# Casting u after the V matrix, and storing the output from SyncE's queue, in a state-space block with two layer norms

## The chip, the cores and the metric

The kernel runs on the 8 cores of one Trainium2 chip. Each core works on its own 2048 rows of the input; the weights are the same for all, and the cores don't talk to each other. The metric is the device time of the slowest core, in microseconds (us).

A core has TensorE (matrix products), VectorE, ScalarE and GpSimd for the elementwise work, and SyncE, which here only issues transfers. SyncE, ScalarE and GpSimd each have a DMA queue of their own; all three are served by the same 16 DMA engines. An engine works its instructions off in program order, and a DMA that has to wait for a semaphore holds up everything that its engine has after it.

## The reference

```python
def reference(...):
    x = L0_attn_u                                   # (8, 2048, 4096) float32
    x = _layernorm(x + _L0_attn_ref(x, ...), axis=-1)
    x = _layernorm(x + _L0_ffn_ref(x, ...), axis=-1)
    return x

def _L0_attn_ref(u, ...):
    ...                                             # K: a filter of 4096 taps from the state-space parameters
    y = jnp.fft.irfft(jnp.fft.rfft(u, n=n) * jnp.fft.rfft(K, n=n), n=n)[..., :L]
    return y + D[0] * u

def _L0_ffn_ref(x, ...):
    s_head = jax.nn.relu(S_top * alpha + beta)
    W_head = U_top * s_head[None, :] @ Vh_top       # rank 64
    W_tail = U_tail * S_tail[None, :] @ Vh_tail     # rank 4032
    delta = Bm * jax.nn.relu(D)[None, :] @ R @ Vh_tail_r   # rank 4
    W_eff = W_head + W_tail + delta
    return jnp.einsum('bsi,oi->bso', x, W_eff) + bias
```

The first half is a causal convolution of each row with a filter of 4096 taps, the second a dense layer of 4096 to 4096 whose weight is a product of two 4096 x 4096 factors.

## The kernel before

**Order.** `build` collects operations with `A(engine, ...)`, each with the keys it reads and writes. `Prog.schedule` turns the keys into semaphore waits. Within one engine the operations run in exactly the order in which they were added; nothing is reordered. Each DMA queue uses 8 semaphores in turn, so a DMA also waits for the eighth one before it on its queue.

**Preparation.** GpSimd's queue first loads the small inputs and constants, then issues the casts from float32 to bfloat16, DRAM to DRAM: four quarters of u into `u_tm` (L266, 512 rows of 4096 each), four column blocks of Vtail and Vtop into `VhPad` (L284, L286, 4096 rows of 1024), four of Utail and Utop into `UPad` (L293, L296). SyncE's queue holds, in this order: the 32 transposes of row block 0 from `u_tm` into `sA` (`u_transposes(0)`, L307); for each of 32 panels of `VhPad` a transpose into one of four SBUF slots (L319) and four stores into the tiled copy `VT` (L327), in groups of four panels; the same for `UPad` and `UT` with two slots, in groups of two. Meanwhile the other engines compute the filter and its Toeplitz blocks `sG`.

**Main loop.** Four row blocks (`rb`) of 512 rows. For each:
- convolution: for b = 0 to 31, b+1 matmuls into a PSUM bank (L669), an eviction by VectorE into `sB` (L675), the square on ScalarE (L678), and from b = 16 on, after block b's matmuls, two matmuls that sum values and squares (L656, L660);
- layer norm 1: statistics, then GpSimd (L715) and VectorE (L718) write the normalised block back into `sA`;
- T1: for 32 panels of `VT`, loaded from ScalarE's queue (L724), 32 matmuls each (L731), eviction into `sB` (L736);
- T2: for 32 panels of `UT`, loaded from SyncE's queue (L761), 32 matmuls each (L769), eviction into `sXq` (L778), stored into `X2S` from ScalarE's queue (L782), squares on ScalarE (L786), sums (L751, L755);
- SyncE issues the transposes of the next block's u (L307);
- layer norm 2: for each of four groups `g_` of 128 rows, SyncE transposes them out of `X2S` (L822) into `sXin` or `sHB`, in turn; GpSimd normalises two halves into `sYout[0]` and `sYout[1]` (L829), and ScalarE's queue stores each half to `OUT` (L835).

The lines that the change touches are L261 to L267, the block of the u casts, and L835, the output store.

Of the kernel before, what the change touches and what calls it, by code (L numbers as in the profile page):

```python
# [13 lines left out]
D = 4096  # L14
# [107 lines left out]
def build(rows):  # L122
# [9 lines left out]
    IN = {}  # L132
# [14 lines left out]
    u_tm = nc.dram_tensor("u_tm", [rows * D], BF16)  # L147
# [86 lines left out]
    A = P.add  # L234
# [25 lines left out]
            continue  # L260
        ld1(cbuf[n][:], IN[n][:, :], "c_" + n)  # L261

    nq = 4 if rows % 4 == 0 and rows >= 512 else 1
    RQ = rows // nq
    for k in range(nq):
        A("gpsimd", lambda g, k=k: [g.dma_start(  # L266
            out=bass.AP(u_tm, k * RQ * D, [[D, RQ], [1, D]]),  # L267
            in_=IN["u"][k * RQ:(k + 1) * RQ, :])],
          writes=(f"u_tm{k}",), ndma=1, tag=f"castu{k}")

    A("gpsimd", lambda g: [g.dma_start(out=sVr4b[:], in_=IN["Vr4"][:, :])],
      writes=("sVr4b",), ndma=1, tag="vr4b")
    A("scalar", lambda s: [
        s.dma_start(out=bass.AP(sUr32f, q * 32, [[128, 128], [4, 8], [1, 4]]),
                    in_=bass.AP(IN["Ur"], q * 8 * 512, [[4, 128], [512, 8], [1, 4]]))
        for q in range(4)],
      writes=("sUr32f",), ndma=4, tag="ur32f")
# [3 lines left out]
    for k in range(4):  # L281
        c0, c1 = 1024 * k, 1024 * (k + 1)
        A("gpsimd", lambda g, c0=c0, c1=c1: [
            g.dma_start(out=bass.AP(VhPad, c0, [[D, 4032], [1, 1024]]),  # L284
                        in_=bass.AP(IN["Vtail"], c0, [[D, 4032], [1, 1024]])),
            g.dma_start(out=bass.AP(VhPad, 4032 * D + c0, [[D, 64], [1, 1024]]),  # L286
                        in_=bass.AP(IN["Vtop"], c0, [[D, 64], [1, 1024]])),
        ], writes=(f"VhPad{k}",), ndma=2, tag=f"castVh{k}")
    for k in range(4):
        c0 = 1024 * k  # L290
        tw = 1024 if k < 3 else 4032 - 3072
        def _ucast(g, c0=c0, tw=tw, k=k):
            out = [g.dma_start(out=bass.AP(UPad, c0, [[D, D], [1, tw]]),  # L293
                               in_=bass.AP(IN["Utail"], c0, [[4032, D], [1, tw]]))]
            if k == 3:
                out.append(g.dma_start(out=bass.AP(UPad, 4032, [[D, D], [1, 64]]),  # L296
                                       in_=bass.AP(IN["Utop"], 0, [[64, D], [1, 64]])))
            return out
        A("gpsimd", _ucast, writes=(f"UPad{k}",), ndma=(2 if k == 3 else 1),
          tag=f"castU{k}")  # L300

    def u_transposes(rb):
        q0 = (rb * RB) // RQ
        q1 = ((rb + 1) * RB - 1) // RQ
        ukeys = tuple(f"u_tm{k}" for k in range(q0, q1 + 1))
        for ic in range(NCH):
            A("sync", lambda s, ic=ic, rb=rb: [s.dma_start(  # L307
                out=chA(ic),
                in_=bass.AP(u_tm, rb * RB * D + ic * 128, [[D, RB], [1, 128]]),
                transpose=True)],  # L310
              reads=ukeys, writes=(f"A{ic}",), ndma=1, tag=f"utr{rb}_{ic}")
# [166 lines left out]
    for k in range(8):  # L478
        A("scalar", lambda s, k=k: [s.dma_start(out=sRows32[k:k + 1, 0:64],
                                                in_=vv8[0:1, k * 64:(k + 1) * 64])],  # L480
# [17 lines left out]
    def dve(fn, reads, writes, tag=""):  # L498
# [81 lines left out]
                                       in_=zrow[:])],  # L580
      reads=("zrow",), writes=("Kpad",), ndma=1, tag="kpad0")
    A("scalar", lambda s: [s.dma_start(out=bass.AP(Kpad, 128, [[32, 128], [1, 32]]),
                                       in_=sKm[:])],
# [13 lines left out]
                                       in_=bass.AP(IN["bias"], 0, [[128, 32], [1, 128]]))],  # L597
# [30 lines left out]
    for h2 in range(2):  # L628
        A("scalar", lambda s, h2=h2: [
            s.dma_start(out=bass.AP(sHF, g * 1024, [[2048, 128], [128, 8], [1, 128]]),  # L630
                        in_=bass.AP(Kpad, 1 + (16 * h2 + 8 * g) * 128,
                                    [[1, 128], [128, 8], [1, 128]]))
# [20 lines left out]
    for rb in range(n_rb):  # L653
# [10 lines left out]
        for b in range(NCH):  # L664
            pk = b % 3
            def conv_mm(t, b=b, pk=pk):
# [7 lines left out]
              writes=(PSK[pk],), tag=f"conv{rb}_{b}")  # L674
# [47 lines left out]
        for rc in range(NCH):  # L722
            slot = rc % 2
            A("scalar", lambda s, rc=rc, slot=slot: [s.dma_start(  # L724
                out=sPan[slot][:], in_=bass.AP(VT, rc * D * 128, [[4096, 128], [1, 4096]]))],
              reads=tuple(f"VT{i}" for i in range(NCH)),
              writes=(f"pan{slot}",), ndma=1, tag=f"t1p{rb}_{rc}")
            pk = rc % 3
            for ic in range(NCH):
# [5 lines left out]
                  writes=(PSK[pk],), tag=f"t1mm{rb}_{rc}_{ic}")  # L735
# [3 lines left out]
        def td_mm(t):  # L739
# [6 lines left out]
          writes=("PS4",), tag=f"tdmm{rb}")  # L746
# [12 lines left out]
        for oc in range(NCH):  # L759
            slot = oc % 2  # L760
            A("sync", lambda s, oc=oc, slot=slot: [s.dma_start(  # L761
                out=sPan[slot][:], in_=bass.AP(UT, oc * D * 128, [[4096, 128], [1, 4096]]))],
              reads=tuple(f"UT{i}" for i in range(NCH)),
              writes=(f"pan{slot}",), ndma=1, tag=f"t2p{rb}_{oc}")
            pk = oc % 3
            def t2_mm(t, oc=oc, slot=slot, pk=pk):
# [10 lines left out]
              writes=(PSK[pk],), tag=f"t2mm{rb}_{oc}")  # L777
# [5 lines left out]
                out=bass.AP(X2S, oc * 128 * rows + rb * RB, [[rows, 128], [1, RB]]),  # L783
                in_=sXq[oc % 4][:, 0:RB])],
# [36 lines left out]
        for g_ in range(NG):  # L821
            A("sync", lambda s, g_=g_, rb=rb, xs=g_ % 2: [s.dma_start(  # L822
                out=(sXin[:] if xs == 0 else sHB[:]),
                in_=bass.AP(X2S, rb * RB + g_ * 128, [[rows, D], [1, 128]]),
                transpose=True)],
              reads=tuple(f"X2S{rb}_{o}" for o in range(NCH)),
              writes=(("XIN" if g_ % 2 == 0 else "sHB"),), ndma=1, tag=f"xintr{rb}_{g_}")
            for hf in range(2):
                A("gpsimd", lambda p, g_=g_, hf=hf, xs=g_ % 2: [p.tensor_scalar(  # L829
                    sYout[hf][:, :],  # L830
                    (sXin[:] if xs == 0 else sHB[:])[:, hf * 2048:(hf + 1) * 2048],
                    m2col[:, g_:g_ + 1], r2col[:, g_:g_ + 1], OP.subtract, OP.mult)],
                  reads=(("XIN" if g_ % 2 == 0 else "sHB"), "m2col", "r2col"),
                  writes=(f"YO{hf}",), tag=f"ln2ap{rb}_{g_}_{hf}")
                A("scalar", lambda s, g_=g_, hf=hf, rb=rb: [s.dma_start(  # L835
                    out=bass.AP(OUT, (rb * RB + g_ * 128) * D + hf * 2048, [[D, 128], [1, 2048]]),
                    in_=sYout[hf][:, :])],
                  reads=(f"YO{hf}",), writes=(f"OUT{rb}_{g_}_{hf}",), ndma=1, tag=f"outst{rb}_{g_}_{hf}")
# [98 lines left out]
```

How the kernel before makes its waits and increments, by code:

```python
    def run_ops(name, eng):  # L856
        for o in by_eng.get(name, ()):
            for (s, v) in o["waits"]:
                eng.wait_ge(sems[s], v)
            instrs = o["fn"](eng)
            if o["ndma"]:
                assert len(instrs) == o["ndma"], (o["tag"], len(instrs), o["ndma"])
                for ins in instrs:
                    ins.then_inc(sems[o["sem"]], 16)
            elif o["marked"]:
                instrs[-1].then_inc(sems[o["sem"]], 1)
```

## Time and profile before

| | us |
|---|---|
| two runs | 4239.08 and 4256.1, median 4247.59 |
| profiled execution | 4248.34 |
| its span on the slowest core (core 5) | 4246.8 |
| spans of the eight cores | 4175.3 to 4246.8 |
| TensorE matmuls busy | 2636.1 (62%) |
| VectorE, ScalarE, GpSimd busy | 520.4, 187.7, 410.0 |

The profile is of one execution on the slowest core. The time of the whole is 1.5 us longer than the span from the first to the last instruction. "Busy" leaves out waiting and the issuing of DMAs; SPq, ACTq and POOLq are the DMA queues as issued by SyncE, ScalarE and GpSimd, and a queue's entry lasts as long as its engine took to issue the transfer. "To landing" is the time from the issue to the end of the transfer.

### The profile page before, as it was taken

The numbers are of one execution on the slowest core, as the hardware profiler recorded it, in microseconds if no ns is written. First come the engines' busy times: TensorE is split into PE (matmuls) and PEld (weight loads), VectorE is DVE, ScalarE is ACT, GpSimd is POOL, SyncE is SP. The second block draws the span as 40 slices with busy tenths as digits, with TensorE's granted clock in tenths as the row PEclk, the third lists the DMA queues.
The fourth block names the chain that finished last, engine by engine and source line by source line (L and its number), as shares of the span: only waits on it lengthen the run. The fifth ranks groups of instructions, "written<-read, shape, count | busy, mean of one in ns | idle before, by whom it ended". The sixth has DMA issues, their size and how long they took to land.

```text
span 4246.8 us, 30141 instructions; the slowest of 8 cores (4175.3 to 4246.8 us)
## 1 busy us (share of the span) xinstructions
PE 2636.1 (62%) x11425; PEld 1115.5 (26%) x11425; DVE 520.4 (12%) x814; ACT 187.7 (4%) x331; POOL 410.0 (10%) x211
## 2 busy tenths in 40 slices
PE   0223830000087622994769999576999966699993
PEld 0111310000033201441324444222444422244441
DVE  1132102000000000001031100103110010311000
ACT  0000100000000000000100000010000001000000
POOL 2000003000000000005030000503000041300005
PEclk9999975555588866997979999797999988799996
DMA  8999999999999998445014444601444460144445
GB/s 99 109 114 120 114 114 114 116 205 205 209 209 192 173 198 201 148 157 158 1 61 158 141 147 155 162 10 50 156 141 147 155 162 21 40 153 145 146 155 155
DMA packets 770034, 575.09 MB, mean 135 GB/s; under 512 B 682616, under 2 KB 703224, under 8 KB 732512
## 3 DMA queue, kind: packets, MB, share of 16 engines
q1 hardware_dynamic: 684544, 302.04, 31.6%
q0 software_dynamic: 38608, 84.30, 18.0%
q10 hardware_dynamic: 46740, 186.82, 13.6%
q8 instruction: 94, 1.54, 0.2%
q14 instruction: 48, 0.39, 0.0%
HBM read 438.88 MB, written 201.34 MB: 151 GB/s over the span
## 4 chain that ended last, share of the span: by engine, by line
PE 45%; SPq 40%; POOL 7%; DVE 3%; issue 2%; DMA 2%; ACT 1%; ACTq 0%; DVEq 0%; POOLq 0%
PE psf L769 20%; SPq L319 19%; PE psf L731 15%; SPq L307 13%; SPq L327 8%; PE psf L669 6%; POOL sYout L829 5%; DVE sA L718 1%; POOL sTmp L715 1%; DMA u_tm<-u 1%; PE psf L772 1%; ACT sSq L678 1%; DVE sB L675 1%; PE psf L751 1%; PE psf L660 1%
## 5 line engine op out<-in xcount | busy, mean ns | idle before, releaser
L731 PE MATMUL psf<-sA,sPan 128*128 128x512 bf16 x4096 | 951.0, 395 | 758.0 <-DMA sPan<-VT 670.9
L769 PE MATMUL psf<-sB,sPan 128*128 128x512 bf16 x4096 | 908.1, 380 | 157.3 <-DMA sPan<-UT 154.4
L731 PEld LDWEIGHTS psf<-sA,sPan 128*128 128x128 bf16 x4096 | 408.7, 100 | 1300.4 <-issue 855.1
L769 PEld LDWEIGHTS psf<-sB,sPan 128*128 128x128 bf16 x4096 | 390.9, 98 | 665.5 <-issue 213.4
L669 PE MATMUL psf<-sA,sG 128*128 128x512 bf16 x2112 | 483.7, 389 | 1.1 <-DVE sG L645 1.1
L829 POOL TENSOR_SCALAR sYout<-sXin,m2col,r2col 128x2048 f32<-128x2048 bf16 x16 | 115.7, 7234 | 2727.9 <-DMA sXin<-X2S 2242.4
L669 PEld LDWEIGHTS psf<-sA,sG 128*128 128x128 bf16 x2112 | 205.8, 100 | 264.1 <-issue 39.3
L736 DVE TENSOR_SCALAR sB<-psf,sScol 128x512 bf16<-128x512 f32 x128 | 96.1, 751 | 1332.6 <-PE psf L731 1332.6
L778 DVE SCALAR_TENSOR_TENSOR sXq<-psf,sBcol,sA 128x512 bf16<-128x512 f32 x128 | 96.1, 751 | 1060.5 <-PE psf L772 1060.5
L660 PE MATMUL psf<-sSq,c_cOnesColb 128*1 128x512 bf16 x128 | 48.9, 382 | 257.8 <-ACT sSq L678 257.8
L786 ACT ACTIVATE sSq<-sXq 128x512 bf16<-128x512 bf16 x128 | 80.6, 630 | 2818.3 <-DVE sXq L778 2796.6
L715 POOL TENSOR_TENSOR sTmp<-sB,sRstd 128x512 bf16<-128x512 bf16 x128 | 144.7, 1151 | 449.4 <-ACT sRstd L710 420.3
L675 DVE SCALAR_TENSOR_TENSOR sB<-sA,Dp,psf 128x512 bf16<-128x512 bf16 x128 | 95.7, 748 | 697.9 <-PE psf L669 697.4
L718 DVE TENSOR_TENSOR sA<-sTmp,sAmn 128x512 bf16<-128x512 bf16 x128 | 103.7, 848 | 182.9 <-POOL sTmp L715 182.7
L829 POOL TENSOR_SCALAR sYout<-sHB,m2col,r2col 128x2048 f32<-128x2048 bf16 x16 | 115.7, 7233 | 0.0
L678 ACT ACTIVATE sSq<-sB 128x512 bf16<-128x512 bf16 x128 | 75.3, 623 | 877.6 <-DVE sB L675 629.4
L660 PEld LDWEIGHTS psf<-sSq,c_cOnesColb 128*1 128x1 bf16 x128 | 10.4, 82 | 283.4 <-issue 275.0
L482 PE MATMUL psf<-c_cIdf,sRows 8*64 8x8 f32 x1 | 0.2, 189 | 107.0 <-DMA sRows<-vv 107.0
L755 PE MATMUL psf<-sSq,c_cOnesColb 128*1 128x512 bf16 x128 | 48.3, 377 | 2.4 <-ACT sSq L786 2.4
L772 PE MATMUL psf<-sTd,sQ 4*128 4x512 bf16 x128 | 49.3, 385 | 0.0
L656 PE MATMUL psf<-sB,c_cOnesColb 128*1 128x512 bf16 x128 | 48.4, 378 | 0.0
L751 PE MATMUL psf<-sXq,c_cOnesColb 128*1 128x512 bf16 x128 | 48.3, 377 | 0.0
(223 smaller groups left out, 458.2 us busy)
## 6 DMA issues: line engine op xcount, KB each, us to landing
sPan<-VT ACTq DMA_DIRECT2D x128, 1024.0 KB, 5.0
sPan<-UT SPq DMA_DIRECT2D x128, 1024.0 KB, 5.7
OUT<-sYout ACTq DMA_DIRECT2D x32, 1024.0 KB, 4.1
VhPad<-Vtail POOLq DMA_DIRECT2D x4, 8064.0 KB, 291.2
UPad<-Utail POOLq DMA_DIRECT2D x3, 8192.0 KB, 249.8
u_tm<-u POOLq DMA_DIRECT2D x4, 4096.0 KB, 96.4
VT<-sPan SPq DMA_DIRECT2D x64, 256.0 KB, 4.5
UT<-sXin SPq DMA_DIRECT2D x64, 256.0 KB, 4.7
```

The lines of the kernel that those rows point to most:

```text
L307: A("sync", lambda s, ic=ic, rb=rb: [s.dma_start(out=chA(ic), in_=bass.AP(u_tm, rb * RB * D + ic * 128, [[D, RB], [1, 128]]), transpose=Tr ...
L319: A("sync", lambda s, ic=ic, slot=slot: [s.dma_start(out=slot_aps[slot], in_=bass.AP(SrcPad, ic * 128, [[D, D], [1, 128]]), transpose=True ...
L327: s.dma_start(out=bass.AP(Dst, g8 * 8 * D * 128 + ic * 128, [[4096, 128], [D * 128, 8], [1, 128]]), in_=bass.AP(slot_aps[slot].tensor, slo ...
L660: A("tensor", lambda t, b=b: [t.matmul(psf[5][0:1, 0:RB], cbuf["cOnesColb"][:, :], sSq[b % 4][:, 0:RB], start=(b == 0), stop=(b == NCH - 1 ...
L669: out.append(t.matmul(psf[pk][:, 0:RB], sG[:, (b - a) * 128:(b - a + 1) * 128], chA(a), start=(a == 0), stop=(a == b)))
L675: A("vector", lambda v, b=b, pk=pk: [v.scalar_tensor_tensor(chB(b), chA(b), Dp1[:, 0:1], psf[pk][:, 0:RB], OP.mult, OP.add)], reads=(f"A{b ...
L678: A("scalar", lambda s, b=b: [s.activation(sSq[b % 4][:, 0:RB], chB(b), AF.Square)], reads=(f"B{b}",), writes=(f"SQ{b % 4}",), tag=f"sq{rb ...
L715: A("gpsimd", lambda g, ic=ic: [g.tensor_tensor(sTmp[ic % 2][:, 0:RB], chB(ic), sRstd[:, 0:RB], OP.mult)], reads=(f"B{ic}", "sRstd"), writ ...
L718: A("vector", lambda v, ic=ic: [v.tensor_tensor(chA(ic), sTmp[ic % 2][:, 0:RB], sAmn[:, 0:RB], OP.add)], reads=(f"TMP{ic % 2}", "sAmn"), w ...
L731: t.matmul(psf[pk][:, 0:RB], sPan[slot][:, ic * 128:(ic + 1) * 128], chA(ic), start=(ic == 0), stop=(ic == NCH - 1))],
L769: out.append(t.matmul(psf[pk][:, 0:RB], sPan[slot][:, rc * 128:(rc + 1) * 128], chB(rc), start=(rc == 0), stop=False))
L829: A("gpsimd", lambda p, g_=g_, hf=hf, xs=g_ % 2: [p.tensor_scalar(sYout[hf][:, :], (sXin[:] if xs == 0 else sHB[:])[:, hf * 2048:(hf + 1) ...
```

## The change

Two edits; nothing else differs.

1. The four casts of u are added after the four casts of `VhPad` (and after the small load of `Vr4`) on GpSimd's queue, and still ahead of the `UPad` casts.
2. The stores of the output halves are issued by SyncE and not by ScalarE. They stand at the same place of the program: on SyncE's queue that is between the transposes of layer norm 2.

```diff
-    nq = 4 if rows % 4 == 0 and rows >= 512 else 1
-    RQ = rows // nq
-    for k in range(nq):
-        A("gpsimd", lambda g, k=k: [g.dma_start(
-            out=bass.AP(u_tm, k * RQ * D, [[D, RQ], [1, D]]),
-            in_=IN["u"][k * RQ:(k + 1) * RQ, :])],
-          writes=(f"u_tm{k}",), ndma=1, tag=f"castu{k}")
 
     A("gpsimd", lambda g: [g.dma_start(out=sVr4b[:], in_=IN["Vr4"][:, :])],
       writes=("sVr4b",), ndma=1, tag="vr4b")
@@ -286,6 +279,15 @@
         ], writes=(f"VhPad{k}",), ndma=2, tag=f"castVh{k}")
+
+    nq = 4 if rows % 4 == 0 and rows >= 512 else 1
+    RQ = rows // nq
+    for k in range(nq):
+        A("gpsimd", lambda g, k=k: [g.dma_start(
+            out=bass.AP(u_tm, k * RQ * D, [[D, RQ], [1, D]]),
+            in_=IN["u"][k * RQ:(k + 1) * RQ, :])],
+          writes=(f"u_tm{k}",), ndma=1, tag=f"castu{k}")
+
     for k in range(4):
@@ -832,7 +834,7 @@
-                A("scalar", lambda s, g_=g_, hf=hf, rb=rb: [s.dma_start(
+                A("sync", lambda s, g_=g_, hf=hf, rb=rb: [s.dma_start(
                     out=bass.AP(OUT, (rb * RB + g_ * 128) * D + hf * 2048, [[D, 128], [1, 2048]]),
```

## Rows read from the trace of the kernel before

**Rows 1.** The page: chain of work that ended last, shares of the span by line.

```profile
PE psf L769 20%; SPq L319 19%; PE psf L731 15%; SPq L307 13%; SPq L327 8%; PE psf L669 6%; POOL sYout L829 5%; DVE sA L718 1%; POOL sTmp L715 1%; DMA u_tm<-u 1%; PE psf L772 1%; ACT sSq L678 1%; DVE sB L675 1%; PE psf L751 1%; PE psf L660 1%
```

**Rows 2.** Timeline of SyncE's queue: start us, us, queue line, operation, count.

```profile
57.24 442.51 SPq L307 DMA_TRANSPOSE sA<-u_tm  x32
...
826.20 28.78 SPq L327 DMA_DIRECT2D VT<-sPan  x8
...
864.36 12.44 SPq L319 DMA_TRANSPOSE sPan<-VhPad  x2
...
887.19 7.96 SPq L327 DMA_DIRECT2D VT<-sPan  x8
...
905.02 12.46 SPq L319 DMA_TRANSPOSE sPan<-VhPad  x2
...
1151.91 6.59 SPq L319 DMA_TRANSPOSE sXin<-UPad  x1
...
1663.66 241.19 SPq L761 DMA_DIRECT2D sPan<-UT  x32
1904.95 41.11 SPq L307 DMA_TRANSPOSE sA<-u_tm  x32
```

**Rows 3.** DMA issues at 17.5, 20 (both rows) and 687 us: KB, us to landing.

```profile
u_tm<-u POOLq DMA_DIRECT2D x1, 4096.0 KB, 39.6
...
VhPad<-Vtail POOLq DMA_DIRECT2D x1, 8064.0 KB, 237.4
sVr4b<-Vr POOLq DMA_DIRECT2D x1, 32.0 KB, 153.1
...
UPad<-Utop POOLq DMA_DIRECT2D x1, 512.0 KB, 166.2
```

**Rows 4.** Block 0's u transposes, 57-171 and 171.5-499 us: issue ns min/median/max, starts.

```profile
L307 SPq DMA_TRANSPOSE sA<-u_tm x4: 1429/6454/108766, 57.2 to 169.1; - x4
...
L307 SPq DMA_TRANSPOSE sA<-u_tm x29: 2076/10185/24659, 169.1 to 489.8; - x29
```

**Rows 5.** Waits over the span: engine, line, releaser: us in total, times, longest.

```profile
PE psf L660 <- ACT sSq L678: 257.8, 64, 56.6
ACT sSq L678 <- POOL sYout L829: 248.2, 3, 83.3
```

**Rows 6.** Line L660, 400 to 600 us (block 0): what its engine waited for, times.

```profile
  ACT sSq L678: 23.6, 16
```

**Rows 7.** Timeline of ScalarE's queue and TensorE, blocks 1, 1 and 0.

```profile
1963.05 50.94 ACTq L835 DMA_DIRECT2D OUT<-sYout  x8
...
2023.69 6.08 PE L669 MATMUL psf<-sA,sG 128*128 128x512 bf16 x18
...
452.33 4.06 PE L669 MATMUL psf<-sA,sG 128*128 128x512 bf16 x18
```

**Rows 8.** The page: GpSimd's DMA queue: packets, MB, share of 16 engines.

```profile
q0 software_dynamic: 38608, 84.30, 18.0%
```

**Rows 9.** Timeline of GpSimd: the fourth VhPad cast's issue, idle before it.

```profile
259.10 1.55 POOL L284 DMA_DIRECT2D VhPad<-Vtail  x1 [232.86 <-issue]
```

**Rows 10.** Timeline of GpSimd in blocks 0, 1 and 3.

```profile
1955.73 14.47 POOL L829 TENSOR_SCALAR sYout<-sXin,m2col,r2col 128x2048 f32<-128x2048 bf16 x2 [1223.55 <-DMA sXin<-X2S]
...
2153.48 2.26 POOL L715 TENSOR_TENSOR sTmp<-sB,sRstd 128x512 bf16<-128x512 bf16 x2 [139.91 <-ACT sRstd L710]
...
4227.70 14.46 POOL L829 TENSOR_SCALAR sYout<-sHB,m2col,r2col 128x2048 f32<-128x2048 bf16 x2
```

**Rows 11.** Tile OUT, whole span: issue ns min/median/max, then us to landing.

```profile
L835 ACTq DMA_DIRECT2D OUT<-sYout x32: 337/338/368, 1963.0 to 4242.2; - x32
...
DMA to landing us min/median/max: 4.1/4.1/4.5
```

**Rows 12.** Transposes from X2S at 1970 (beside a store) and 4176 us (none).

```profile
DMA to landing us min/median/max: 8.8/8.8/8.8
...
DMA to landing us min/median/max: 6.6/6.6/6.6
```

## The prediction, made before the changed kernel was run

> **What bounds the kernel now.** I read the chain that ended last first [rows 1]. Two kinds of entry fill it: TensorE's matmuls of the two dense stages (L769, L731) and SPq, SyncE's own DMA queue (L319, L307, L327). In order of time the SPq part is one piece: SyncE issues transposes and stores without a gap from 57.24 us until the first panel of stage T2 is loaded at 1663.66 us [rows 2]. So for the first 1664 us the kernel lasts as long as SyncE's queue, and what ends later on TensorE, VectorE or ScalarE there is hidden. After it the three remaining row blocks run on TensorE with a pause between blocks, and the last layer norm ends the span. So there are three places to price: the opening, the three block changes, the tail.
>
> In the opening the same instruction is slow or fast by what runs beside it. The 32 transposes of block 0 take 442.51 us; the 32 of block 1, with no cast running, take 41.11 us, 1.28 us each [rows 2]. The first four VhPad panels are through only at 826.20 us; the next four take 864.36 to 887.19, 22.8 us. What runs beside the slow ones are the GpSimd casts, issued from 17.5 us on and landed at 687.2 + 166.2 = 853.4 us [rows 3]. The two kinds of cast slow them differently: beside the u casts (until about 173 us, when the small load queued behind them at 20 us lands, 153.1 later [rows 3]) one single transpose held SyncE for 108.8 us; beside the V and U casts the next 29 took (499.8 - 169.1)/29 = 11.4 us each, the 499.8 being 57.24 + 442.51 [rows 2, 4]. The four panels (4096 rows, worth 8 of a 512-row transpose each) took 326/32 = 10.2 us per unit.
>
> At the block changes the views of waits and of time go together. ScalarE waited 248.2 us, three times, for the GpSimd layer norm [rows 5]: its queue holds the eight output stores, each waiting for its half tile, from 1963.05 to 2014 [rows 7]. The squares of the next convolution (L678) are queued behind them, and TensorE stood up to 56.6 us for the first of them at its sum-of-squares matmul (L660). Over the kernel that wait is 257.8 us [rows 5], of which block 0, where no store is in the way, has 23.6 [rows 6].
>
> **The change part by part.**
>
> *Casts reordered.* The u casts move behind the VhPad casts on GpSimd's queue; SyncE still has the u transposes first, and everything else it issues is behind them. So SyncE now starts when VhPad and the first u cast are through. The cast packets occupied 18.0% of 16 engines' span, 0.18 x 4246.8 = 764 us [rows 8], although they stretch over 853.4 - 17.5 = 836 us: the rest went to the transposes between them. The first u cast, nearly alone, took 39.6 us for 4096 KB [rows 3], and all four took (173 - 17.5)/4 = 39; at that pace a VhPad cast of 8064 KB takes 76 us. With transposes beside them the eight big casts and Utop took 853.4 - 173 = 680 us, 84 each. Below, then, the four VhPad casts take 300 us (taken), above 340.
> SyncE starts at 17.5 + 300 + 39 = 357 us instead of 57. The u transposes run as before, first beside three u casts and then beside the U casts: 442 us, to 799. Casts end: 764 us of packets plus about 35 transposes at 1.28 us, 17.5 + 764 + 45 = 826; adding up the parts gives 357 + 115 + 337 = 809. I take 812. So the first VhPad panels start at 799 and only one unit of 32 is done when the casts are over; the other panels go at the free pace, 22 us, and their stores at the free pace too, 887.19 to 905.02, 17.8 us, where before they took 38. The first group ends at 812 + 22 + 18 = 852, against 864.36: **12 us earlier**. Above: VhPad casts gain nothing, SyncE starts at 397, its u transposes end at 839, the casts at 853, the group at 853 + 22 + 18 = 893: 29 us later. Below I go to 15 us earlier, what the 809 gives. I take the lower end, because the 764 us of packet time and the 39 us of the u cast agree. Everything behind (28 VhPad panels, 32 UPad panels, the T1 loads beside them) keeps its order and shifts with it.
> What the 300 us later start of block 0 costs: nothing. Its last transpose lands about 815, its last convolution block, sums and normalisation take some 60 us more, an estimate from the same stretch of block 1 (the last matmuls of the convolution to the last of 16 pairs of L715, which begin at 2153.48 [rows 10]), and T1 waits for the last VT store, which before was issued just ahead of 1151.91 [rows 2]. The cover is some 270 us; gone, it would cost its excess. GpSimd's issues: before, the fourth VhPad cast waited until 259.10 [rows 9], when the first had landed, 237.4 us after its issue at 20 us [rows 3]; three big casts fit. The same pace keeps two casts queued at all times, and GpSimd is free for L715 before 815.
>
> *Output stores moved from ScalarE's to SyncE's queue.* 32 issues of 0.34 us [rows 11]. Removed: ScalarE's wait. The squares then follow the convolution's evictions as in block 0, so the wait falls from 257.8 to 4 x 23.6 = 94.4: 163.4 us less. After each pause the next 18 matmuls took 6.08 us instead of block 0's 4.06 [rows 7]: 2.0 us each, 6 in all. Together **169 us earlier**, all on TensorE's path.
> Added: on SyncE's queue the stores stand between the X2S transposes (L822). The third and fourth already waited for their buffer. The second, to be hidden under GpSimd's first two halves, now is issued behind the second store, which waits for those halves; so do the others. GpSimd's period of 14.47 us [rows 10] becomes 14.5 + 0.1 + 0.34 for the store's issue + the transpose's landing + 0.6 to start. A transpose beside a store on the other queue landed after 8.8 us, one without after 6.6 [rows 12]; behind the store on the same queue it can be at worst the two in sequence, 4.1 [rows 11] + 6.6 = 10.7. The period is 24.4 to 26.3, three times 9.9 to 11.8: 30 to 35 us. I take 33.
> The Trainium skill, DMA: Bandwidth & Descriptors, section "Two DMAs through the same engine are not ordered", says that descriptors of one queue start in order. By it the transposes would start behind the store, the 10.7 and 35 us; the traces show no such pair, so this stays a page's word.
> At blocks 0 to 2 these 33 us are hidden: GpSimd is free at 1955.7 + 4 x 14.47 + 33 = 2047, and next needed at 2153.48 [rows 10], which moves up by 57 to 2096. The cover is 49 us. Behind them on SyncE's queue stand the next block's UT loads (L761), whose panel buffers T1 frees only at its end. In the last block nothing hides them: the eight halves end at 4227.70 + 14.46 = 4242.2 [rows 10] and the span 4.6 us later. **33 us later.**
>
> The sum, against the profiled execution's 4248.3 us (span 4246.8, 1.5 around it; the median of the runs shown is 4247.6, so no correction): 4248.3 - 12 - 169 + 33 = **4100 us**, bounds 4248.3 - 15 - 169 + 30 = 4094 and 4248.3 + 29 - 169 + 35 = 4143.
>
> **The rivals.**
> *The opening moves whole (slower).* SyncE's work takes as long as before after its later start: 300 us more. 4248.3 + 300 - 169 + 33 = 4412. It needs the panels' 80 us each to be their own, not the casts'; it ends slower than before once the opening costs more than 136 us. For: SyncE has no gap. Against: the very next group took 22.8 us [rows 2]. 5%.
> *The casts gain nothing from being alone.* For: the packets are of another size than u's. 4143. 20%.
> *The stores' queue makes no difference.* The squares wait for something else, TensorE's pause stays, the tail is paid: 4248.3 - 12 + 33 = 4269. Against: block 0's 23.6. The Trainium skill, same page, "Issuing engines are not separate DMA queues", holds that the issuing engine changes only the sequencer's time, "which is usually small"; by that rule this would be the result, but here the row of ScalarE's 248.2 us speaks against it. 8%.
> *The transpose behind a store takes twice as long*, 17.7 us: 27 us more in the tail, 4127; the cover at the other blocks still holds (it would break at 25 us per transpose). 5%.
>
> **How the numbers follow.** My forecast 62%, the rivals as given. Faster by over 2% (below 4163; about what a measurement of this kernel can tell from no change) holds the forecast, the second and the fourth rival: 87%. Within 2%: the third, 8%. Slower: the first, 5%. The range goes from 4070, since the slowest of eight cores is what counts and they lie 70 us apart (4175 to 4247), to 4150, above the second rival.
>
> **What would show it.** SyncE's first transpose at 350 to 400 us; utr over about 442 us; the first VhPad group ending at 850 (right), 893 (second rival) or beyond 1100 (first); the first T2 load near 1652. L660's wait near 94 us with no single one above 2, ScalarE never waiting for L829. GpSimd's pairs of halves 24 to 26 us apart, the last ending about 4094. Wrong would be L715 starting late because GpSimd is still at L829, or TensorE waiting anew for u_tm at a block change.

## The result, and the profile after

The changed kernel took 4098.5 us (median of 11 runs, 4075 to 4474), the kernel before, run beside it, 4251.2; the ratio is 0.967, 95% interval 0.962 to 0.971. The medians are over all runs, while the ratios here and below leave out the runs in which one die showed a lower granted clock (0.80 against 0.89 in the 4474 us one). The forecast was 4100 with a range of 4070 to 4150. The profiled execution's slowest core is now core 2, with a span of 4122.4 us; before it was core 5 with 4246.8. Lines behind L267 keep their work under a number that is 2 higher (L829 is now L831, L835 is L837, L660 is L662); between L266 and L286 they moved with the casts.

The chain that ended last and the longest waits, as [rows 1] and [rows 5] showed them before:

```profile
PE psf L771 21%; PE psf L733 15%; SPq L321 13%; SPq L309 12%; SPq L329 8%; PE psf L671 6%; POOL sYout L831 2%; DVE sA L720 2%; POOL sTmp L717 1%; PE psf L774 1%; DMA sHB<-X2S 1%; PE psf L753 1%; DVE sB L677 1%; PE psf L662 1%
```

```profile
PE psf L662 <- ACT sSq L680: 93.8, 64, 1.8
...
POOL sYout L831 <- DMA sHB<-X2S: 77.7, 8, 10.8
```

GpSimd's layer norm 2 went from 5% of the chain to 2%, ScalarE no longer waits for it at all, and the wait of the sum-of-squares matmul fell from 257.8 us to 93.8, none of them over 1.8. What is new is GpSimd's own wait for the transposes from X2S, 9 to 11 us each time.

SyncE's queue, start and duration, for [rows 2]:

```profile
389.37 426.96 SPq L309 DMA_TRANSPOSE sA<-u_tm  x32
816.48 27.76 SPq L321 DMA_TRANSPOSE sPan<-VhPad  x2
...
855.79 7.94 SPq L329 DMA_DIRECT2D VT<-sPan  x8
...
873.57 12.59 SPq L321 DMA_TRANSPOSE sPan<-VhPad  x2
...
1685.17 240.72 SPq L763 DMA_DIRECT2D sPan<-UT  x32
...
1985.30 7.57 SPq L837 DMA_DIRECT2D OUT<-sYout  x2
1992.97 6.56 SPq L824 DMA_TRANSPOSE sHB<-X2S  x1
...
2371.54 248.72 SPq L763 DMA_DIRECT2D sPan<-UT  x32
...
3064.28 248.72 SPq L763 DMA_DIRECT2D sPan<-UT  x32
...
3757.17 248.41 SPq L763 DMA_DIRECT2D sPan<-UT  x32
```

SyncE starts 332 us later than before (389.37 against 57.24) and yet has its first group of VhPad panels done at 873.57, against 864.36. The first loads of T2 mark the blocks. They lie 686.4, 692.7 and 692.9 us apart; before, at 1663.66, 2407.43, 3158.16 and 3909.34, they lay 743.8, 750.7 and 751.2 apart. So three block changes gave 174 us. From the last of them to the end of the span it is 365.2 us, where it was 337.5: the tail costs 28. The first of these loads itself is 21.5 us later than before. With it the sum closes: 21.5 - 173.7 + 27.8 = -124.4 us, the difference of the two spans.

GpSimd in the last block, the tail itself, with the idle time before each pair of halves:

```profile
4031.69 14.47 POOL L831 TENSOR_SCALAR sYout<-sXin,m2col,r2col 128x2048 f32<-128x2048 bf16 x2 [484.63 <-ACT r2col L821]
4055.51 14.47 POOL L831 TENSOR_SCALAR sYout<-sHB,m2col,r2col 128x2048 f32<-128x2048 bf16 x2 [9.35 <-DMA sHB<-X2S]
4079.21 14.47 POOL L831 TENSOR_SCALAR sYout<-sXin,m2col,r2col 128x2048 f32<-128x2048 bf16 x2 [9.24 <-DMA sXin<-X2S]
4103.36 14.47 POOL L831 TENSOR_SCALAR sYout<-sHB,m2col,r2col 128x2048 f32<-128x2048 bf16 x2 [9.68 <-DMA sHB<-X2S]
```

9.35 + 9.24 + 9.68 = 28.3 us.

### The profile page after: what moved, and what is told of

It is laid out like the page before. It is cut to its first block, busy times and chain, and to the rows that moved or that the text cites. A ratio compares the mean times of both kernels' runs of the same rounds, so it can differ in the third digit from the quotient of the medians.

```text
span 4122.4 us, 29911 instructions; the slowest of 8 cores (4034.6 to 4122.4 us)
## 1 busy us (share of the span) xinstructions
PE 2644.2 (64%) x11204; PEld 1118.5 (27%) x11425; DVE 519.2 (13%) x814; ACT 192.9 (5%) x331; POOL 410.2 (10%) x211
## 3 DMA queue, kind: packets, MB, share of 16 engines
q0 software_dynamic: 38608, 84.30, 19.2%
## 4 chain that ended last, share of the span: by engine, by line
PE 46%; SPq 33%; another core or an unknown queue 10%; POOL 4%; DVE 3%; DMA 2%; issue 2%; ACT 1%; DVEq 0%; ACTq 0%; POOLq 0%
PE psf L771 21%; PE psf L733 15%; SPq L321 13%; SPq L309 12%; SPq L329 8%; PE psf L671 6%; POOL sYout L831 2%; DVE sA L720 2%; POOL sTmp L717 1%; PE psf L774 1%; DMA sHB<-X2S 1%; PE psf L753 1%; DVE sB L677 1%; PE psf L662 1%
## 5 line engine op out<-in xcount | busy, mean ns | idle before, releaser
L733 PE MATMUL psf<-sA,sPan 128*128 128x512 bf16 x4012 | 936.1, 392 | 523.1 <-DMA sPan<-VT 429.0
L671 PE MATMUL psf<-sA,sG 128*128 128x512 bf16 x2067 | 514.0, 407 | 309.2 <-DMA sA<-u_tm 306.6
L831 POOL TENSOR_SCALAR sYout<-sXin,m2col,r2col 128x2048 f32<-128x2048 bf16 x16 | 115.8, 7239 | 2612.9 <-DMA sXin<-X2S 2128.2
L717 POOL TENSOR_TENSOR sTmp<-sB,sRstd 128x512 bf16<-128x512 bf16 x128 | 144.8, 1152 | 375.2 <-ACT sRstd L712 346.0
L831 POOL TENSOR_SCALAR sYout<-sHB,m2col,r2col 128x2048 f32<-128x2048 bf16 x16 | 115.8, 7239 | 77.7 <-DMA sHB<-X2S 77.7
L662 PE MATMUL psf<-sSq,c_cOnesColb 128*1 128x512 bf16 x128 | 48.3, 378 | 93.8 <-ACT sSq L680 93.8
```

What stands on the lines that cost most here:

```text
L671: out.append(t.matmul(psf[pk][:, 0:RB], sG[:, (b - a) * 128:(b - a + 1) * 128], chA(a), start=(a == 0), stop=(a == b)))
L717: A("gpsimd", lambda g, ic=ic: [g.tensor_tensor(sTmp[ic % 2][:, 0:RB], chB(ic), sRstd[:, 0:RB], OP.mult)], reads=(f"B{ic}", "sRstd"), writ ...
L733: t.matmul(psf[pk][:, 0:RB], sPan[slot][:, ic * 128:(ic + 1) * 128], chA(ic), start=(ic == 0), stop=(ic == NCH - 1))],
```

## The experiments

All ratios are to the kernel before, run beside them on the same chip. Theory A, formed on the two traces: the stores' move is the whole gain, the order of the casts hardly moves the end of a stretch that is full of DMA work anyway. Its rivals: the cast order brought (part of) the gain (C); it brought my 12 us (B); SyncE's work moves whole with its start (D).

### e1: the casts reordered, the stores left alone

```diff
-                A("sync", lambda s, g_=g_, hf=hf, rb=rb: [s.dma_start(      # of the changed kernel
+                A("scalar", lambda s, g_=g_, hf=hf, rb=rb: [s.dma_start(
```

> The u casts moved behind the VhPad casts, the output stores left on ScalarE's queue. Theory A, from the changed kernel's trace (SyncE starts its transposes at 389 us, the first VhPad group ends at 873 us on average over the cores, where it was 866): the order of the casts moves the end by under 15 us, 4251 + 8 = 4259, ratio 1.00. Theory B, my prediction's step: 12 us earlier, 4239. Theory C, the cast order brought the gain and the stores nothing: about 4100. In the trace A and B want L660's counterpart, the sum-of-squares matmul, still to wait about 257 us in total for the squares.

Ratio 1.0007 (0.9985 to 1.0028). Its waits:

```profile
PE psf L662 <- ACT sSq L680: 257.1, 64, 56.4
ACT sSq L680 <- POOL sYout L831: 246.8, 3, 82.9
```

These are [rows 5] again. The cast order alone changes the time by nothing that can be measured; C falls. Of A and B the interval (6 us faster to 12 slower) fits A's 8 us and excludes B's 12 us gain.

### e2 and e2b: the stores moved, the casts left alone

```diff
-                A("scalar", lambda s, g_=g_, hf=hf, rb=rb: [s.dma_start(    # of the kernel before
+                A("sync", lambda s, g_=g_, hf=hf, rb=rb: [s.dma_start(
```

> The output stores on SyncE's queue, the casts in their old order. Theory A: the whole gain is here, 4251 - 174 (three block changes) + 28 (the tail) = 4105, and about 8 us below the kernel with both edits, whose ratio is 0.967; so a ratio near 0.965. Theory C: no gain, 4250 to 4280. SyncE's first transpose at 57 us and its first VhPad group done at about 866 us; the sum-of-squares wait near 94 us.

The timed runs scattered too far for an interval (median 4147.8, 4060 to 4520, against 4225.3). The trace agreed with A: the wait at L660 was 93.8 us. So the same kernel was run again.

> The kernel of e2 again (output stores on SyncE's queue, casts in their old order), whose few timed runs scattered too far for an interval; its trace had the wait of the sum-of-squares matmul at 93.8 us and core spans of 4020 to 4076. With the casts alone at a ratio of 1.0007, theory A wants all of the gain here: ratio 0.960 to 0.970, about that of both edits (0.967). Theory C, that the two edits need each other, wants clearly less gain than both have.

Ratio 0.9675 (0.9616 to 0.9734), the same as with both edits. Its T2 loads begin at 1630.51, 2317.78, 3010.76 and 3703.60 us, so the blocks are 687.3, 693.0 and 692.8 us long, as in the changed kernel. Within the intervals all of the gain is the stores'.

### e3: the transposes one group ahead of the stores

```diff
+        xin_tr(0)
         for g_ in range(NG):
-            A("sync", ... in_=bass.AP(X2S, rb * RB + g_ * 128, ...), transpose=True)   # now xin_tr(g_)
+            if g_ + 1 < NG:
+                xin_tr(g_ + 1)
```

> Both edits, and on SyncE's queue the X2S transpose of group g+1 is issued ahead of the two output stores of group g. If the tail's extra 28 us come from the transposes queued behind the stores, GpSimd's eight halves follow each other without a gap again in the last block (58 us instead of 86) and the time falls by 28 us against the kernel with both edits, ratio 0.960 instead of 0.967. If they come from the stores being on the same queue as the transposes (a transpose slower beside them), GpSimd still waits and no more than 10 us are won. At the other block changes nothing moves in either case.

Ratio 0.9603 (0.9571 to 0.9635), 27 us below the changed kernel's 0.9666 at 4225 us. GpSimd in the last block:

```profile
3997.55 14.46 POOL L835 TENSOR_SCALAR sYout<-sXin,m2col,r2col 128x2048 f32<-128x2048 bf16 x2 [484.76 <-ACT r2col L821]
4012.01 14.46 POOL L835 TENSOR_SCALAR sYout<-sHB,m2col,r2col 128x2048 f32<-128x2048 bf16 x2
4026.47 14.46 POOL L835 TENSOR_SCALAR sYout<-sXin,m2col,r2col 128x2048 f32<-128x2048 bf16 x2
4040.92 14.46 POOL L835 TENSOR_SCALAR sYout<-sHB,m2col,r2col 128x2048 f32<-128x2048 bf16 x2
```

The gaps are gone, with the stores still on SyncE's queue, and from the last first T2 load to the end it is 337.0 us again. The tail's cost was the order within the queue. The wait at the sum-of-squares matmul stays at 93.7 us.

### e4: the u casts behind the UPad casts too

```diff
     for k in range(4):        # castU0 to castU3
         ...
+    for k in range(nq):       # castu0 to castu3, moved here from ahead of castU0
+        A("gpsimd", ... u_tm ...)
```

> Both edits, and the u casts moved still further back, behind the UPad casts too, so that SyncE can start its queue only when nearly all casts are done, at about 725 us instead of 389. Theory A, the opening is a fixed amount of DMA work and the transposes cost little once the casts are over: 3 u casts with SyncE nearly standing still (to 838 us), then 29 transposes at 1.28 us and the first VhPad group at the free pace, done at about 916 us instead of 873; the time is 40 us longer than with both edits, ratio about 0.977. Theory D, SyncE's work moves whole with its start: the group ends 336 us later, at about 1209, and the time is about 4430, ratio 1.045.

Ratio 0.9718 (0.9691 to 0.9745). On core 2:

```profile
695.85 146.15 SPq L309 DMA_TRANSPOSE sA<-u_tm  x32
842.09 9.97 SPq L321 DMA_TRANSPOSE sPan<-VhPad  x2
...
881.38 13.14 SPq L321 DMA_TRANSPOSE sPan<-VhPad  x2
```

SyncE's start is 639 us later than in the kernel before, and the first group ends 17 us later; averaged over the cores of runs on this chip it ends at 855.7 (old order, e2), 861.1 (e1) and 884.1 us (e4). D, which wanted 1209, falls. A's mechanism holds, and its 916 was too late, since the casts left alone were faster than it assumed.

The chain of the same core shows what the late transposes meet: three issued beside the last u casts, the third standing until they end (it is issued until 800.9 us), the rest at the free pace.

```profile
695.85 1.28 SPq L309
697.18 1.43 SPq L309
698.66 102.25 SPq L309
800.95 3.31 SPq L309
804.30 1.26 SPq L309
805.60 1.26 SPq L309
```

So all casts, with the small loads but hardly a transpose beside them, last from 18 to 801 us: 783 us.

### e5 and e6: the row size of the casts

```diff
         A("gpsimd", lambda g, k=k: [g.dma_start(                 # e5: u in rows of 4 KB
-            out=bass.AP(u_tm, k * RQ * D, [[D, RQ], [1, D]]), in_=IN["u"][k * RQ:(k + 1) * RQ, :])],
-          ..., ndma=1)
+            out=bass.AP(u_tm, k * RQ * D + c * 1024, [[D, RQ], [1, 1024]]),
+            in_=bass.AP(IN["u"], k * RQ * D + c * 1024, [[D, RQ], [1, 1024]])) for c in range(4)],
+          ..., ndma=4)
```

> Both edits, and each u cast split into four column blocks, so that its rows are 4 KB of float32 as in the V and U casts, and not 16 KB. If the 110 us in which one u transpose stands still come from the size of the rows it has to take turns with, the stall is gone: no transpose over 30 us, the 32 of block 0 through in about 350 us instead of 427. If they come from anything else of the u casts (their number, their place), the stall stays near 110. In both cases the end of the first VhPad group moves by less than 10 us from 861 to 873, since the casts' end sets it.

```diff
-            g.dma_start(out=bass.AP(VhPad, c0, [[D, 4032], [1, 1024]]),           # e6: V, U in rows of 16 KB
-                        in_=bass.AP(IN["Vtail"], c0, [[D, 4032], [1, 1024]])),
+            g.dma_start(out=bass.AP(VhPad, r0 * D, [[D, 1008], [1, D]]),
+                        in_=bass.AP(IN["Vtail"], r0 * D, [[D, 1008], [1, D]])),
 ...
```

Here `r0` is 1008 times the block's number. Vtop and U are cut likewise, and each panel's transpose then waits for all four blocks.

> Both edits, and the V and U casts cut into blocks of whole rows (16 KB of float32) instead of columns of 4 KB. Theory A with turns by row: the transposes stand nearly still beside all casts (about 37 us each, some 12 of 32 done when the casts end), the casts end 30 to 50 us earlier since less goes in between, and the rest of the transposes run free: the first VhPad group ends 16 us earlier than with both edits, ratio 0.963 instead of 0.967. If row size doesn't matter the 32 transposes again take about 427 us. If the casts don't gain from being left alone, the group ends 35 us later, ratio 0.975.

The u transposes of block 0: issue ns min/median/max, first and last start. First the changed kernel on core 5, only the 6 of 32 that start before 530 us; then all 32 of e5 and of e6, each on its slowest core.

```profile
L309 SPq DMA_TRANSPOSE sA<-u_tm x6: 1283/6884/110666, 389.3 to 516.7; - x6
```

```profile
L310 SPq DMA_TRANSPOSE sA<-u_tm x32: 1539/9776/20870, 384.9 to 696.0; - x32
```

```profile
L308 SPq DMA_TRANSPOSE sA<-u_tm x32: 1212/1224/113981, 365.7 to 820.0; - x32
```

e5 has no issue over 21 us, where the changed kernel has one of 110.7: with casts of 4 KB rows the stall is gone, and the 32 take 321 us instead of 427. (The median of all 32 of the changed kernel is 9.8 us too, since most of them run beside the U casts, whose rows are 4 KB in both.) In e6 the reverse, as its chain shows:

```profile
368.57 113.98 SPq L308
482.60 42.53 SPq L308
...
532.70 79.02 SPq L308
611.76 37.14 SPq L308
648.94 37.28 SPq L308
...
816.08 1.21 SPq L308
```

The long issues go on beside the U casts (from 482 us), until the last big cast lands at 791 us, and then it is 1.2 us each. By then 12 of the 32 are through, as expected: 36 us each, against 10 each for the 32 of e5. So a transpose waits longer beside larger rows, roughly in proportion for the two row sizes tried. The Trainium skill (DMA: Bandwidth & Descriptors, "Queues, rings and completion order") says that each DMA engine takes turns between queues packet by packet. The traces fit that: in e6 the same 84.30 MB of casts go in 11024 packets instead of 38608, so each is larger, and the waits are longer.

And the end of it all hardly moves. The first VhPad group of cores 0, 3, 5 and 7 is through, on average and on the same chip, at 855 us in e2b (old order), 860 in e7 (the changed kernel's opening), 859 in e6 and 854 in e5. In e6 the casts are over at 801 us and in e7 at 833, as expected some 30 us apart, but in e6 20 of the u transposes are still to come. e6's ratio is 0.9666 (0.9613 to 0.9718), that of the changed kernel. I had given e6 16 us for casts that are left alone. GpSimd's next big cast is issued when an old one has landed: at 98.4, 175.5, 251.6 and 328.6 us in e6, 76 to 77 apart, and in e4 76 to 79 apart but for one of 88 beside the filter's loads. So the larger rows gain next to nothing by themselves. e6 has no such 88: in it the filter's Toeplitz loads come only at 500 us and not at 264, and SyncE's transposes start at 366 instead of 385 (e7). e5 was run once, 4085 us.

### e7 and e8: what bounds it next

```diff
-        LAG = 16          # e7, on top of e3
+        LAG = 3
...
-            A("gpsimd", lambda g, ic=ic: [g.tensor_tensor(sTmp[ic % 2][:, 0:RB], chB(ic),   # e8, on top of e7
+            A("vector", lambda g, ic=ic: [g.tensor_tensor(sTmp[ic % 2][:, 0:RB], chB(ic),
```

> e3 (both edits, transposes of layer norm 2 issued one group ahead of the stores), and the sums of the convolution follow 3 blocks behind instead of 16. There are four square tiles, so with 16 each sum waits for the square of the block just evicted, 1.45 us each, 94 us in all, of which the three later blocks (70 us) lie on the path. With 3 each sum reads its own block's square, which changes the statistics a little. Expected: the wait of the sum-of-squares matmul near 10 us, 65 to 75 us less than e3, ratio 0.943 to 0.946 against e3's 0.960. If that wait only hides another one (VectorE's evictions), the gain is under 30 us.

Ratio 0.9422 (0.9366 to 0.9478). The groups by line of e7, busy time, mean ns | idle before:

```profile
L717 POOL TENSOR_TENSOR sTmp<-sB,sRstd 128x512 bf16<-128x512 bf16 x128 | 144.7, 1151 | 384.5 <-ACT sRstd L712 355.3 <-DVE sA L720 29.2
L720 DVE TENSOR_TENSOR sA<-sTmp,sAmn 128x512 bf16<-128x512 bf16 x128 | 103.7, 848 | 74.2 <-POOL sTmp L717 74.0 <-issue 0.2
L662 PE MATMUL psf<-sSq,c_cOnesColb 128*1 128x512 bf16 x128 | 49.8, 389 | 0.7 <-ACT sSq L680 0.7
```

The edit does more than shorten a wait. There are four square tiles, and block b's square is in tile b % 4. With `LAG = 16` the sum for block b - 16 comes after block b's square was written and reads the same tile: the kernels before and after sum the squares of blocks 16 to 31, those of 28 to 31 five times over, and leave out those of 0 to 15. That is also why each sum waits for the newest square. With `LAG = 3` each block's own square is summed, and it is ready.

The 93.7 us of waiting are 0.7, and the blocks are 663.3 to 669.7 us long where e3's are 688.2 to 693.6: 23 to 25 us each, the 23.6 us that [rows 6] showed per block. The ratio fell by 0.018, 76 us, where 65 to 75 were expected; its interval reaches over 20 us to each side, and the blocks give the finer figure, 72 us.

> e7, and the first product of layer norm 1 (L717 of the changed kernel) runs on VectorE instead of GpSimd, so that both steps of it are VectorE's. In e7 a pair takes 1.37 us (GpSimd 1.15 us, VectorE's 0.85 us partly behind it), 44 us per block, with TensorE mostly waiting. If VectorE's 0.85 us is its own time, two of them make 1.6 us per chunk, 54 us per block: 30 us slower than e7 over three blocks, ratio 0.949. If it is that long only because GpSimd works at the same time, and alone it is below 0.5 us, the block's normalisation takes under 32 us: at least 36 us faster than e7, ratio 0.934 or less.

Ratio 0.9355 (0.9252 to 0.9458); the same groups:

```profile
L720 DVE TENSOR_TENSOR sA<-sTmp,sAmn 128x512 bf16<-128x512 bf16 x128 | 54.5, 425 | 16.5 <-ACT sAmn L714 3.3 <-DVE sTmp L717 0.5
L717 DVE TENSOR_TENSOR sTmp<-sB,sRstd 128x512 bf16<-128x512 bf16 x128 | 53.8, 420 | 1.3 <-ACT sRstd L712 1.3
```

VectorE's own addition takes 425 ns with GpSimd idle and 848 beside it. Two of them make 0.85 us per chunk instead of 1.37. The blocks are 649.5, 655.4 and 655.3 us long, 14 us shorter than e7's each, a little less than 32 chunks of 0.5 us give; over three blocks that is 42 us, where at least 36 were expected. By the timed runs alone e8 can't be told from e7, since the intervals overlap; the block lengths tell them apart. The Trainium skill (SBUF — State Buffer, "Who interferes with whom") has VectorE instructions with two SBUF inputs contend with GpSimd instructions that read SBUF; the traces agree, with 848 ns in e7 and 425 in e8. e8 beats both kernels.

## Why the prediction was right

**The block changes (169 us forecast, 174 measured).** Block 0 served as the model of a block without stores in ScalarE's queue: 4 x 23.6 = 94.4 us were forecast for the wait and 93.8 measured. The other 6 us came too. After the pause of block 1 the granted clock averaged 0.64 over 6.5 us, and 18 matmuls took 6.08 us; in the changed kernel it is 1.00 there, and 17 take 3.84. Together the blocks are 57.4, 58.0 and 58.3 us shorter, 1.5 more each than the sum. All of block 1's gain lies between the first matmul of its convolution and its first L717, 223.0 us before and 165.4 after; what the 4 to 5 us beyond the sum are stays open.

**The tail (33 us forecast, 28 measured).** The mechanism was right, and e3 shows it by removing it. The size was the transpose's landing behind a store on its own queue, which I had put between 8.8 us, the row of a store on the other queue [rows 12], and 10.7, store and transpose in sequence. The changed kernel has 8.2 to 8.7 in the last block (up to 10.0 in others, where it is hidden), so the pairs of halves lie 23.7 to 24.2 us apart and not 24.4 to 26.3, and the 28 us fall below the stated 30 to 35. The rule of ordered starts, by which the prediction got the 10.7 and 35 us, gave the wrong sum here. The step from the rule to the sum was the wrong one: the Trainium skill (DMA: Bandwidth & Descriptors, "Two DMAs through the same engine are not ordered") says that descriptors start in order but are pipelined, and a transfer that overlaps its predecessor doesn't contradict that.

**The cover at the other blocks.** GpSimd was to be free at 2047 and needed at 2096, 49 us. In the changed kernel L717 waited 51.6, 52.6 and 52.0 us for ScalarE, never the other way.

**The casts (12 us earlier forecast, about 5 us later measured; e1: no difference).** The 5 us are the first VhPad group's end, averaged over the cores: 861.1 in e1 against 855.7 in e2, and 872.6 against 866.3 in the first two traces. This step had the wrong sign, and it was covered by the range and offset by the errors of the other two. Its structure held: SyncE's late start is paid back when the casts are over. Two sizes failed. First, the time of the casts by themselves. I read it as 764 us from the packets' 18.0% [rows 8]. e4 has 783, and the share for the same 38608 packets was 18.0% before and 19.2% after, so it isn't a cost that can be carried from run to run. With 41 us for the transposes in between it gives the 842 us at which the changed kernel's casts ended, not my 812. Second, the start: from the first VhPad issue to the landing of the first u cast it was 372 us and not 339. On core 2 the casts were issued at 17.8, 19.9, 21.9 and 106.3 us and landed 80.8, 158.4, 235.4 and 240.0 later, one after another in 81, 80, 79 and 89 us, and the first u cast took 43; the 89 fell together with the loads of the filter's Toeplitz blocks, 264 to 328 us on ScalarE's queue, which I had left out. The u transposes, 427 us instead of 442, and the panels' head start of 26 us before the casts ended gave part of it back.

```profile
264.43 63.80 ACTq L632 DMA_DIRECT2D sHF<-Kpad  x4
```

**The rivals.** The whole move of the opening (5%) was refuted by e4 in the sharpest form: 639 us of delay put off the first VhPad group by 28 us on average. "The stores make no difference" (8%) was refuted by e2b. "The casts gain nothing from being alone" (20%) was nearer to the truth for the opening than my forecast: SyncE's start at 389 us lies near its 397, not near 357; but the first group ended at 873 and not 893. A doubled transpose behind a store did not occur.

That the sum hit 4100 to 2 us is in part luck: the terms were off by +17, -5 and -5 us, and the run beside it had another median, 4251, than the one that the sum started from. With the measured terms the sum from 4251 is 4251 + 5 - 174 + 28 = 4110.

A term was left out altogether. "Everything behind keeps its order and shifts with it" put the first T2 load near 1652 us; it came at 1685.17, 21.5 us later than before, of which the first VhPad group explains 9. Within one execution the cores end that group within 18 us of each other (854 to 872 before, 868 to 876 after), but their first T2 loads lie 73 us apart before (1591 to 1664) and 91 after (1595 to 1685). They drift apart in between, mostly while the UPad panels are transposed (first UPad transpose: 1136 to 1161 before, 1157 to 1165 after). From there on their block lengths agree within 4 us, so this stretch picks the slowest core and moves its time by tens of us. Why it differs between cores no run here shows.

## What to carry to other kernels

A store that waits for its producer holds everything behind it in its engine's program; look for what is queued behind it, and read the price from a place of the same kernel where it isn't in the way. Put it on a queue whose next work is far off, and issue what the producer needs next ahead of it. In this kernel's opening, in which the DMA engines are busy nearly throughout, moving transfers about changed who waits, and the end by little: 639 us of delay in SyncE's start cost 28 us.

## What the runs showed of the hardware that I had not expected

- A transpose that shares the DMA engines with casts from another queue waited longer the larger the rows of the casts: one of 512 x 128 took 1.2 to 1.3 us alone, 9.8 (median) beside casts of 4 KB rows, and mostly 37 to 114 beside casts of 16 KB rows (e5, e6).
- Casts from DRAM to DRAM ran at the same pace with rows of 4 and 16 KB, 8 MB written in 76 to 79 us with little else going on (e4, e6).
- A transpose issued right behind a store on the same queue landed hardly later (8.2 to 8.7 us, 10.0 at most) than one beside a store on another queue (8.8).
- VectorE's addition of two 128 x 512 bf16 tiles took 425 ns with GpSimd idle (e8) and 848 beside GpSimd's product (e7).
